# Attention, layer norm and an int8 layer on one core: other unit numbers in the tables of the schedule

### What is the reference?

```python
def attn(x, Wq, Wk, Wv, Wo):                 # x: 8 x 512 x 512, float32
    q, k, v = heads(x @ Wq, 16), heads(x @ Wk, 4), heads(x @ Wv, 4)
    k, v = repeat(k, 4), repeat(v, 4)
    a = softmax(q @ k.T / sqrt(32))
    return merge(a @ v) @ Wo
def ffn(x, weight, bias):
    w_scale = max(abs(weight), axis=1) / 127
    x_scale = max(abs(x), axis=2) / 127
    acc = round(x / x_scale) @ round(weight / w_scale).T    # integers
    return acc * x_scale * w_scale + bias
x = layernorm(x + attn(x)); x = layernorm(x + ffn(x))
```

### What does the change do?

Only numbers in the tables change: the same instructions are issued on the same engines, at other places among the units. The diff, cut to the entries with the larger moves and those spoken of later:

```diff
 MIDDLE = dict(
...
-    front_pe={Q3: (0, 1, 3, 4), 0: (5,), 1: (11,), 2: (13,), 3: (16,), K: (18, 22), Q0: (23, 24, 26, 27), V: (29, 30), VT: (32,), Q1: (35, 37), Q2: (44, 45)},
-    sums_pe=(5, 18, 39, 54),
-    correct_dve=(7, 18, 40, 55),
-    scale_dve=(7, 23, 40, 55),
-    norm_dve=(9, 26, 45, 56),
-    max_lo_dve=(11, 26, 45, 59),
-    o_lo_dve=(12, 29, 47, 63),
-    wo_pe=((9, 11, 14), (19, 20, 21, 22), (31, 34), (39, 40, 42)),
-    load_sp=(3, 17, 24, 37),
-    res1_dve=(15, 22, 34, 42),
-    stats1_dve=(17, 22, 35, 44),
-    rstd1_pool=(20, 27, 38, 45),
-    turn_sp=(20, 29, 42, 50),
-    bias_pool=(25, 37, 45, 53),
-    ffn_pe=(27, 36, 48, 56),
-    rescale_dve=(29, 36, 50, 57),
-    res2_dve=(30, 36, 52, 60),
-    stats2_dve=(33, 37, 52, 61),
...
+    front_pe={Q3: (0, 1, 2, 4), 0: (5,), 1: (10,), 2: (13,), 3: (16,), K: (19, 22), Q0: (24, 25, 26, 27), V: (29, 30), VT: (32,), Q1: (35, 38), Q2: (44, 45)},
+    sums_pe=(5, 19, 35, 53),
+    correct_dve=(7, 23, 41, 55),
+    scale_dve=(7, 23, 42, 55),
+    norm_dve=(8, 26, 43, 57),
+    max_lo_dve=(13, 25, 44, 59),
+    o_lo_dve=(12, 29, 48, 63),
+    wo_pe=((9, 11, 14), (18, 20, 21, 22), (31, 34), (40, 42, 43)),
+    load_sp=(6, 13, 27, 36),
+    res1_dve=(13, 21, 34, 43),
+    stats1_dve=(14, 25, 35, 43),
+    rstd1_pool=(21, 28, 37, 48),
+    turn_sp=(14, 29, 41, 51),
+    bias_pool=(29, 36, 45, 56),
+    ffn_pe=(28, 36, 48, 57),
+    rescale_dve=(29, 36, 51, 58),
+    res2_dve=(29, 37, 53, 61),
+    stats2_dve=(31, 37, 54, 61),
...
 FIRST = dict(
...
-    sums_pe=(10, 23, 35, 53),
-    inv_act=(18, 23, 37, 53),
-    correct_dve=(0, 22, 38, 55),
-    max_lo_dve=(12, 26, 42, 57),
-    o_hi_act=(14, 30, 50, 61),
...
+    sums_pe=(9, 23, 36, 52),
+    inv_act=(13, 23, 35, 53),
+    correct_dve=(2, 24, 37, 55),
+    max_lo_dve=(14, 30, 42, 61),
+    o_hi_act=(13, 29, 45, 63),
...
 LAST = dict(
...
-    sums_pe=(6, 22, 37, 55),
-    wo_pe=((10, 11, 12, 14), (20, 23), (31, 33, 35, 36), (40, 44)),
-    stats1_dve=(15, 26, 36, 44),
-    rstd1_pool=(18, 30, 42, 47),
-    turn_sp=(26, 30, 46, 58),
-    norm2_act=(35, 46, 59, 63))
...
+    sums_pe=(6, 18, 39, 56),
+    wo_pe=((8, 10, 11, 13), (16, 23), (30, 33, 35, 36), (39, 40)),
+    stats1_dve=(19, 24, 37, 45),
+    rstd1_pool=(24, 29, 37, 51),
+    turn_sp=(17, 33, 48, 51),
+    norm2_act=(35, 51, 60, 63))
...
-WO_HI_ACT = (0, 1, 3, 5)
-WO_LO_DVE = (0, 5, 7, 8)
-WEIGHT_DVE = (3, 21, 34, 39)
-WEIGHT_T_PE = (9, 27, 43, 44)
-WEIGHT_LOAD_SP = (0, 4, 19, 34)
+WO_HI_ACT = (0, 1, 3, 6)
+WO_LO_DVE = (1, 2, 7, 8)
+WEIGHT_DVE = (4, 22, 35, 39)
+WEIGHT_T_PE = (13, 26, 37, 46)
+WEIGHT_LOAD_SP = (6, 14, 32, 33)
...
-LAST_WO_PE = (45, 57, 59)
+LAST_WO_PE = (45, 57, 58)
...
-LAST_STEPS = dict(res1=2, rstd1=6, norm1=5, maxx=8, round=9, bias=13, xqt=8, xq=11, ffn=10, rescale=16, res2=17, rstd2=19, norm2=38)
+LAST_STEPS = dict(res1=1, rstd1=5, norm1=3, maxx=9, round=8, bias=15, xqt=4, xq=11, ffn=7, rescale=18, res2=20, rstd2=24, norm2=32)
 LAST_TILE = 2
-LAST_PV = {12: 59, 13: 59, 14: 61}
+LAST_PV = {12: 60, 13: 61, 14: 63}
```

More of the change, by code:

```diff
@@ L49 @@
 MIDDLE = dict(
-    front_pe={Q3: (0, 1, 3, 4), 0: (5,), 1: (11,), 2: (13,), 3: (16,), K: (18, 22), Q0: (23, 24, 26, 27), V: (29, 30), VT: (32,), Q1: (35, 37), Q2: (44, 45)},
-    front_act={Q3: 3, 0: 5, 1: 10, 2: 12, 3: 16, K: 22, Q0: 27, V: 31, VT: 32, Q1: 37, Q2: 45},
-    front_dve={Q3: 4, 0: 6, 1: 11, 2: 13, 3: 17, K: 22, Q0: 27, Q1: 39, Q2: 45},
-    sums_pe=(5, 18, 39, 54),
-    inv_act=(6, 17, 39, 54),
-    correct_dve=(7, 18, 40, 55),
-    scale_dve=(7, 23, 40, 55),
-    norm_dve=(9, 26, 45, 56),
@@ L58 @@
-    max_pe=(10, 24, 44, 57),
-    max_hi_act=(10, 25, 45, 56),
-    max_lo_dve=(11, 26, 45, 59),
-    o_hi_act=(10, 29, 46, 59),
-    o_lo_dve=(12, 29, 47, 63),
-    wo_pe=((9, 11, 14), (19, 20, 21, 22), (31, 34), (39, 40, 42)),
-    load_sp=(3, 17, 24, 37),
-    res1_dve=(15, 22, 34, 42),
-    stats1_dve=(17, 22, 35, 44),
-    rstd1_pool=(20, 27, 38, 45),
[L68 to L71, removed]
-    turn_sp=(20, 29, 42, 50),
@@ L73 @@
-    bias_pool=(25, 37, 45, 53),
-    load_x_sp=(0, 1, 3, 6),
-    ffn_pe=(27, 36, 48, 56),
-    rescale_dve=(29, 36, 50, 57),
-    res2_dve=(30, 36, 52, 60),
-    stats2_dve=(33, 37, 52, 61),
-    rstd2_pool=(37, 40, 58, 63),
-    norm2_act=(35, 40, 55, 62))
-FIRST = dict(
-    front_pe={Q3: (5,), 0: (8,), 1: (10,), 2: (12,), 3: (13,), K: (17, 19, 21, 22), Q0: (23, 24), V: (28, 29), VT: (32,), Q1: (36, 38, 41), Q2: (44, 50)},
-    front_act={Q3: 5, 0: 8, 1: 10, 2: 12, 3: 15, K: 22, Q0: 24, V: 30, VT: 35, Q1: 41, Q2: 52},
-    front_dve={Q3: 7, 0: 8, 1: 10, 2: 12, 3: 15, K: 21, Q0: 26, Q1: 42, Q2: 52},
-    sums_pe=(10, 23, 35, 53),
-    inv_act=(18, 23, 37, 53),
-    correct_dve=(0, 22, 38, 55),
[L88 to L91, removed]
-    max_lo_dve=(12, 26, 42, 57),
-    o_hi_act=(14, 30, 50, 61),
-    o_lo_dve=(3, 30, 52, 62),
-    load_x_sp=(0, 2, 2, 6))
+    front_pe={Q3: (0, 1, 2, 4), 0: (5,), 1: (10,), 2: (13,), 3: (16,), K: (19, 22), Q0: (24, 25, 26, 27), V: (29, 30), VT: (32,), Q1: (35, 38), Q2: (44, 45)},
@@ new lines @@
+    front_act={Q3: 4, 0: 5, 1: 9, 2: 12, 3: 17, K: 22, Q0: 27, V: 31, VT: 32, Q1: 38, Q2: 45},
+    front_dve={Q3: 4, 0: 6, 1: 11, 2: 13, 3: 17, K: 21, Q0: 27, Q1: 38, Q2: 45},
+    sums_pe=(5, 19, 35, 53),
+    inv_act=(6, 19, 38, 54),
+    correct_dve=(7, 23, 41, 55),
+    scale_dve=(7, 23, 42, 55),
+    norm_dve=(8, 26, 43, 57),
+    max_pe=(10, 25, 44, 57),
+    max_hi_act=(10, 25, 44, 56),
+    max_lo_dve=(13, 25, 44, 59),
+    o_hi_act=(11, 28, 44, 61),
+    o_lo_dve=(12, 29, 48, 63),
+    wo_pe=((9, 11, 14), (18, 20, 21, 22), (31, 34), (40, 42, 43)),
@@ new lines @@
+    load_sp=(6, 13, 27, 36),
+    res1_dve=(13, 21, 34, 43),
+    stats1_dve=(14, 25, 35, 43),
+    rstd1_pool=(21, 28, 37, 48),
+    norm1_act=(17, 27, 36, 45),
+    maxx_dve=(20, 28, 38, 46),
+    round_act=(23, 29, 40, 48),
+    unround_act=(23, 29, 42, 51),
+    turn_sp=(14, 29, 41, 51),
+    bias_pool=(29, 36, 45, 56),
+    load_x_sp=(0, 1, 2, 11),
+    ffn_pe=(28, 36, 48, 57),
+    rescale_dve=(29, 36, 51, 58),
+    res2_dve=(29, 37, 53, 61),
+    stats2_dve=(31, 37, 54, 61),
+    rstd2_pool=(37, 43, 58, 63),
@@ new lines @@
+    norm2_act=(35, 41, 57, 63))
+FIRST = dict(
+    front_pe={Q3: (4,), 0: (8,), 1: (11,), 2: (13,), 3: (14,), K: (17, 18, 19, 21), Q0: (23, 24), V: (29, 31), VT: (35,), Q1: (37, 40, 41), Q2: (44, 50)},
+    front_act={Q3: 4, 0: 7, 1: 11, 2: 12, 3: 13, K: 21, Q0: 24, V: 29, VT: 34, Q1: 41, Q2: 50},
+    front_dve={Q3: 6, 0: 9, 1: 11, 2: 13, 3: 14, K: 21, Q0: 24, Q1: 42, Q2: 52},
+    sums_pe=(9, 23, 36, 52),
+    inv_act=(13, 23, 35, 53),
+    correct_dve=(2, 24, 37, 55),
+    scale_dve=(17, 24, 40, 55),
+    norm_dve=(3, 31, 45, 62),
+    max_pe=(9, 25, 42, 57),
+    max_hi_act=(9, 28, 41, 57),
+    max_lo_dve=(14, 30, 42, 61),
+    o_hi_act=(13, 29, 45, 63),
+    o_lo_dve=(0, 32, 49, 63),
+    load_x_sp=(1, 2, 4, 5))
@@ L96 @@
 LAST = dict(
-    front_pe={Q3: (1, 3, 5, 9)},
+    front_pe={Q3: (1, 2, 5, 8)},
     front_act={Q3: 9},
     front_dve={Q3: 13},
-    sums_pe=(6, 22, 37, 55),
[L101 to L109, removed]
-    wo_pe=((10, 11, 12, 14), (20, 23), (31, 33, 35, 36), (40, 44)),
@@ L111 @@
-    load_sp=(4, 18, 28, 42),
-    res1_dve=(15, 25, 35, 43),
-    stats1_dve=(15, 26, 36, 44),
-    rstd1_pool=(18, 30, 42, 47),
[L115 to L118, removed]
-    turn_sp=(26, 30, 46, 58),
[L120 to L126, removed]
@@ L127 @@
-    norm2_act=(35, 46, 59, 63))
+    sums_pe=(6, 18, 39, 56),
+    inv_act=(5, 19, 39, 56),
+    correct_dve=(6, 23, 41, 54),
+    scale_dve=(7, 23, 41, 55),
+    norm_dve=(8, 32, 42, 55),
+    max_pe=(12, 26, 42, 63),
+    max_hi_act=(12, 28, 44, 62),
+    max_lo_dve=(13, 29, 45, 63),
+    o_hi_act=(8, 33, 42, 61),
+    o_lo_dve=(10, 35, 44, 62),
+    wo_pe=((8, 10, 11, 13), (16, 23), (30, 33, 35, 36), (39, 40)),
+    load_sp=(2, 15, 23, 43),
+    res1_dve=(13, 23, 36, 42),
+    stats1_dve=(19, 24, 37, 45),
@@ L130, in plan_of @@
+    rstd1_pool=(24, 29, 37, 51),
+    norm1_act=(21, 28, 38, 55),
+    maxx_dve=(22, 30, 39, 45),
+    round_act=(23, 31, 39, 58),
+    unround_act=(23, 31, 45, 58),
+    turn_sp=(17, 33, 48, 51),
+    bias_pool=(28, 35, 52, 59),
+    load_x_sp=(23, 36, 53, 61),
+    ffn_pe=(25, 38, 53, 62),
+    rescale_dve=(26, 37, 51, 62),
+    res2_dve=(28, 39, 51, 63),
+    stats2_dve=(30, 39, 52, 63),
+    rstd2_pool=(33, 47, 57, 63),
+    norm2_act=(35, 51, 60, 63))
 def plan_of(front, tail):
     return MIDDLE if front and tail else FIRST if front else LAST
-WO_HI_ACT = (0, 1, 3, 5)
```

### Where does the old version spend its time?

The page is one execution under the profiler, slowest core; times in us unless marked ns, Lnnn a source line. Parts: engine busy times, 40 slices in busy tenths (PEclk is TensorE's granted clock), DMA queues, the critical chain, the costliest instruction groups (busy, mean ns, idle before and its releaser), DMA issues.

```text
span 785.0 us, 12325 instructions
## 1 busy us (share of the span) xinstructions
PE 737.0 (94%) x3700; PEld 433.5 (55%) x3700; DVE 611.3 (78%) x1090; ACT 479.3 (61%) x872; POOL 598.1 (76%) x705
## 2 busy tenths in 40 slices
PE   8789899998999999999999999999999999999993
PEld 6466555665366654566446663566545764454451
DVE  3797778777987788886978789777888879789546
ACT  3165556655765666666666567656666666666735
POOL 4168858676997689884987769876898859989935
PEclk9799999999999999999999999999999999999997
DMA  7632224143341343233332432314322333122111
GB/s 206 176 98 59 56 58 106 42 100 90 69 122 38 102 99 101 57 81 88 89 96 55 97 99 64 108 48 101 100 87 74 75 92 91 42 62 62 49 48 54
DMA packets 56386, 65.57 MB, mean 84 GB/s; under 512 B 25665, under 2 KB 27713, under 8 KB 56321
## 3 DMA queue, kind: packets, MB, share of 16 engines
q1 hardware_dynamic: 55152, 61.91, 29.6%
q0 software_dynamic: 1168, 2.89, 1.5%
HBM read 20.71 MB, written 8.39 MB: 37 GB/s over the span
## 4 chain that ended last, share of the span: by engine, by line
PE 56%; POOL 10%; issue 9%; SPq 8%; DVE 8%; ACT 4%; DMA 3%; POOLq 2%; DVEq 0%; ACTq 0%
PE front_bank L341 11%; PE s_bank L385 10%; PE o_bank L433 10%; PE tail_bank L341 9%; PE st_bank L416 9%; POOL prob_sum L1080 7%; SPq L312 7%; DVE row_max L865 4%; PE z_bank L459 3%; ACT probs L695 2%; PE front_bank L348 1%; PE tail_bank L529 1%; POOLq L1089 1%; DMA xq_sb<-round_sb 1%; POOLq L1087 1%
## 5 line engine op out<-in xcount | busy, mean ns | idle before, releaser
L695 ACT ACTIVATE probs<-st_bank 128x512 f32<-128x512 f32 x512 | 293.9, 595 | 156.1 <-PE st_bank L416 149.3
L865 DVE TENSOR_REDUCE row_max<-s_bank 128x1 f32<-128x512 f32 x496 | 327.6, 681 | 73.2 <-PE s_bank L385 71.8
L1080 POOL TENSOR_TENSOR prob_sum<-prob_sum,probs 128x512 f32<-128x512 f32 x248 | 310.9, 1287 | 3.1 <-ACT probs L695 3.1
L385 PE MATMUL s_bank<-k_stack,q_stack 96*128 96x512 f32 x496 | 219.9, 445 | 15.6 <-DVE row_max L865 14.0
L416 PE MATMUL st_bank<-q_stack,k_stack 98*128 98x512 f32 x512 | 207.8, 408 | 5.4 <-ACT probs L695 3.6
L1080 POOL TENSOR_TENSOR prob_sum<-probs 128x512 f32<-128x512 f32 x128 | 161.9, 1288 | 54.3 <-PE z_bank L459 30.6
L385 PEld LDWEIGHTS s_bank<-k_stack,q_stack 96*128 96x128 f32 x496 | 93.9, 190 | 106.9 <-DVE row_max L865 45.0
L433 PE MATMUL o_bank<-probs,v_tok 128*32 128x512 f32 x1024 | 126.1, 610 | 0.1
L416 PEld LDWEIGHTS st_bank<-q_stack,k_stack 98*128 98x128 f32 x512 | 97.3, 190 | 34.4 <-ACT probs L695 18.3
L1085 POOL TENSOR_TENSOR rs<-mv,small 128x1 f32<-128x1 f32 x64 | 12.2, 191 | 75.3 <-DVE mv L915 75.2
L433 PEld LDWEIGHTS o_bank<-probs,v_tok 128*32 128x32 f32 x1024 | 27.1, 110 | 63.4 <-issue 56.4
(11 more groups left out here) (199 smaller groups left out, 988.5 us busy)
## 6 DMA issues: line engine op xcount, KB each, us to landing
q_stack<-q_parts SPq DMA_DIRECT2D x348, 64.0 KB, 2.0
x_tok<-in_L_attn_x SPq DMA_DIRECT2D x36, 256.0 KB, 3.0
y_sb<-in_L_attn_x SPq DMA_DIRECT2D x28, 256.0 KB, 2.8
out<-z_sb SPq DMA_DIRECT2D x28, 256.0 KB, 2.1
k_stack<-k_parts SPq DMA_DIRECT2D x84, 64.0 KB, 2.0
probs<-in_L_attn_Wq SPq DMA_DIRECT2D x1, 1024.0 KB, 8.0
prob_sum<-in_L_attn_Wo POOLq DMA_DIRECT2D x4, 256.0 KB, 4.5
q_stack<-neg_max SPq DMA_DIRECT2D x64, 8.0 KB, 1.9
```

Of the source, the lines that this page charges most:

```text
L385: nc.tensor.matmul(s_bank[:, qt % 2, :], q_stack[0:STACK, i, j, qt * P:(qt + 1) * P], k_stack[0:STACK, p, j, :], start=True, stop=True).th ...
L695: nc.scalar.activation(probs[:, kt, j, :], st_bank[:, j % 2, :], ACT.Exp, scale=SCALE).then_inc(exp_done, 1)
L865: nc.vector.tensor_reduce(row_max[:, i % 2, j * QT + qt:j * QT + qt + 1], s_bank[:, qt % 2, :], AX_X, ALU.max).then_inc(max_done, 1)
L1080: nc.gpsimd.tensor_tensor(prob_sum[:, j, :], first, probs[:, kt, j, :], ALU.add).then_inc(sum_done, 1)
```

### What were the times without the change?

| | before |
|---|---|
| time, median of 3 runs | 783.24 us (781.97 to 787.49) |
| span of the profiled execution | 785.0 us |
| TensorE matmul busy | 737.0 us (94%) |
| VectorE busy | 611.3 us (78%) |
| GpSimd busy | 598.1 us (76%) |
| ScalarE busy | 479.3 us (61%) |
| chain that ended last, by engine | PE 56%, POOL 10%, issue 9%, SPq 8%, DVE 8%, ACT 4% |

### Did it help?

Slower: a run takes 1.2% more time than it did.

| | before | after |
|---|---|---|
| time, median | 784.44 us (781.97 to 787.49) | 797.64 us (795.1 to 798.7) |
| ratio after / before, 95% interval | | 1.0124 (1.0071 to 1.0177) |
| span of the profiled execution | 785.0 us | 796.7 us |

A forecast was written before the change was run, and what follows sets the result against it. The prediction took the order in which TensorE, VectorE and ScalarE hand units round as the bound, with GpSimd's additions close behind. It summed 783 - 9 (row-maxima waits) + 4 (waits elsewhere) = 778 us, range 763 to 792 us.

The forecast's parts named there:

- about 1 us either way: Edges of the kernel, first batch and last tail: they should change by about 1 us either way.
- What bounds the middle: Middle batches, about 90 us each: bound by the order TensorE, VectorE and ScalarE hand units round, GpSimd's additions close behind.
- A fifth of the 45.0 us: TensorE's weight loads for the scores, behind VectorE's row maxima: a fifth of the 45.0 us wait goes, about 9 us.
- The 4 us that were to come back: Of the 9 us won at the row maxima, about 4 us return as waits elsewhere, other units becoming crowded.
- the 5 us of the forecast: Net gain at the row maxima: 9 us less wait, 4 us back elsewhere, in 783 - 9 + 4 = 778 us.
- The scaling and normalization that the forecast gives to the third group at units 41 to 44: VectorE's pieces: the tables bunch the third group's scaling, normalization and residual at units 41 to 44.
- The strongest way to the other side: Second group's sums, unit 39 to 35, wait for GpSimd about 2 us per middle batch; 794 us; slower by over 1%: 0.23.

### Why was the prediction wrong?

The forecast was 778 us, 0.7% faster, within 763 to 792 us. The time was 797.64 us, slower by 1.2% (ratio 1.0071 to 1.0177) and outside the range.

**Main cause.** The loss is at the two edges that the forecast had put at "about 1 us either way". In the profiled executions the first batch went from 86.58 to 93.61 us (7.0 more) and the closing behind the last exponential from 32.29 to 37.00 us (4.7 more), while the six middle batches stayed at 550 us. With the tables of the first batch and the weight's preparation alone the kernel took 796.82 us (ratio 1.0130, 1.0083 to 1.0178), with those of the last batch and the closing alone 795.07 us (1.0112, 1.0078 to 1.0145), with those of the middle batches alone 787.51 us (1.0008, 0.9983 to 1.0034). That the loss lies in the edges' tables is shown. The two parts alone add up to 2.4%, twice what all tables cost together, and why is open.

**How the edges lose.** An engine goes through its list in order, and in the new tables some pieces stand ahead of what feeds them, with the exponentials or the closing behind them.
- First batch: ScalarE's split of a group's output stands at unit 29 and its source on VectorE at 31 (wait of 2.84 us), ScalarE's copy of V at 29 and V's second half on TensorE at 31 (1.88 us more). The maxima that unit 32 needs are made at unit 30 instead of 26, and leave SyncE behind 12 transfers of Q, at 83.89 instead of 77.34 us. With the first-batch tables new and of them V, the normalization, SyncE's order and the weight's loads put back, the hold at units 28 to 30 was gone (19.3 us from unit 16 to 30, 23.0 with none put back, 18.6 in the kernel before). But of 7.5 us lost from unit 16 to 36, 4.7 remained, as the scores of unit 32 then waited for the maxima made at unit 30, at a lower clock for part of the time. So the holds overlap. That the late maxima alone account for what is left is read from the trace and wasn't tried by itself.
- Closing: a normalization of batch 6 at unit 63 waits 4.93 us for GpSimd, and the reciprocal of batch 7 stands behind it. With that one piece moved behind the reciprocal the closing fell from 37.00 to 34.86 us; the rest is late sums on TensorE and about 1 us of new closing steps. The time didn't show the 2.1 us (ratio 1.0151 against 1.0124, overlapping).
- Clock: in kernels with the same orders from unit 16 to 36 of the first batch that stretch took 29.91 us at a granted clock of 1.00 and 33.11 us at 0.90. By these two executions 3.9 us of its loss of 7.1 us are orders and 3.2 us the half clock.

**The steps, one by one.**
- *What bounds the middle: the order in which the engines hand units round.* Nothing speaks against it, but it was no place for a gain.
- *A fifth of the 45.0 us that weight loads wait for row maxima goes, about 9 us, of which about 4 come back.* With the middle tables alone the wait did fall by 8.1 us, to 36.9: the size was right. The 4 us that were to come back were mis-sized: about all of it came back, as the ratio of 1.0008 (0.9983 to 1.0034) leaves room for a gain of 1.3 us at most, against the 5 us of the forecast. Where it went isn't shown; ScalarE's wait for score tiles rose from 149.3 to 184.3 us, the weight loads' wait for their own issue from 43.6 to 54.9 us, and the middle batches of that execution had a slightly lower clock (0.98, not 0.99). (The scaling and normalization that the forecast gives to the third group at units 41 to 44 are the second's; nothing rests on that.)
- *The edges change by about 1 us either way.* The step that failed most: the first batch grew by 7.0 us, the last batch with its closing by 5.9. It was a guess without a row: the chain of waits behind the last exponential, and the new places of producer and consumer in the first batch's table, had not been put side by side.
- *The strongest way to the other side: sums at unit 35 wait for GpSimd, 2 us in each of six batches, about 794 us.* The direction came, and a time near it, but not by this mechanism, so that was luck: with the middle tables alone the waits of the sums for GpSimd went from 1.1 to 1.4 us in the whole span, with all tables to 3.1 us, and the middle is neutral.

### What carries over to other kernels?

When only places in in-order lists change, compare for each moved piece the place of the consumer with that of its producer on the other engine, first of all where nothing overlaps the loss: in a start-up batch and behind the last unit. A shorter wait in a steady stage is no gain by itself; look for it among the other engines' waits before it is booked. Where two holds lie side by side, undoing one moves the wait to the next piece, so look for all of them before judging one alone, and read a reordered queue to its end for what now comes late. Compare such stretches at equal granted clock.

### What did the runs show of the hardware?

**VectorE's scalings last longer beside GpSimd's additions.** Four 128x128 scalings (line 972) on VectorE took 1.90 us together before and 3.96 us after. Their instructions, shortest/median/longest in ns, first and last start in us, before and after:

```profile
L972 DVE TENSOR_SCALAR y_sb<-ident,x_scale x4: 278/282/1316, 101.7 to 102.3; 128x128 f32<-128x128 f32 x4
```

```profile
L972 DVE TENSOR_SCALAR y_sb<-ident,x_scale x4: 274/1302/1310, 104.9 to 108.6; 128x128 f32<-128x128 f32 x4
```

and GpSimd in the same stretch after:

```profile
103.57 4.99 POOL L1080 TENSOR_TENSOR prob_sum<-prob_sum,probs 128x512 f32<-128x512 f32 x4 [0.62 <-ACT probs L695]
```

A scaling lasts 0.28 us, and about 1.30 us beside GpSimd's additions, which here follow each other without a gap (four in 4.99 us): one such scaling before, where a single addition ran beside them, and most of the four after. Row maxima, at 0.68 us, are as fast as ever beside the additions. The Trainium skill ("SBUF — State Buffer", section "Who interferes with whom") says that a VectorE operation in a two-port mode, which tensor_scalar can enter, and a GpSimd operation shut each other out of a shared port pair for a whole instruction, and that tensor_reduce on trn2 never contends; the trace agrees for the first, with 0.28 against 1.30 us, and shows 0.68 us for row maxima, whose input here lies in PSUM.

**The clock takes part in a change of order.** In the profiled execution of the kernel after, TensorE stood 2.6 us for the maxima, up to 86.4 us, and from 86 to 93 us the mean granted clock was 0.52, so nearly all of it at 1.2 instead of 2.4 GHz; a score matmul (line 385) then took 0.43 us in the chain of waits instead of 0.24. With the same orders the stretch of units 16 to 36 took 33.11, 31.58 or 29.91 us at a mean clock of 0.90, 0.95 or 1.00. The Trainium skill ("TensorE: Matmul & The Clock Gate", section "Terms") puts the cost of a throttled time at that time by the share of the clock that is missing, an estimate of 3.3 us here ((1 - 0.90) x 33.11 us); the trace has 3.2 us.

**SyncE issues one 32-row transfer each 0.63 us** (12 in 7.5 us), so a batch of 12 ahead of an urgent one takes as long as five units of the first batch (93.61 us / 64 each).
